# Two matmul groups of an attention state update taken in turn over two quarters of PSUM's partitions, attention's parts given new places, and the expert routing's search and inversion rewritten

### Which function is being tuned?

```python
def reference(x, ...):
    x = x + 0.5 * ffn(layernorm(x), router_w, wg, wu, wd)
    x = x + attn(layernorm(x), ...)
    x = x + 0.5 * ffn(layernorm(x), router_w, wg, wu, wd)
    return x

def attn(x, ...):                       # 8 heads of 32, S is 32 x 32 for each head
    h = rmsnorm(x, ln1_w)
    q, k = l2norm(silu(h @ qw)), l2norm(silu(h @ kw))
    v, beta, g = silu(h @ vw), sigmoid(h @ bw), -exp(A_log) * softplus(h @ aw + dt_bias)
    def step(S, (q_t, k_t, v_t, b_t, g_t)):
        Sg = exp(g_t) * S
        S = Sg + outer(b_t * k_t, v_t - k_t @ Sg)
        return S, q_t @ S
    o = rmsnorm(scan(step), onorm_w) * silu(h @ gw)
    x1 = x + (o @ ow) * 0.5
    return x1 + silu(rmsnorm(x1, ln2_w) @ fcw) @ pw * 0.5

def ffn(x, ...):                        # 8 experts, top 2, capacity 1.25 N / E
    topw, topi = top_k(softmax(x @ router_w.T), 2)
    # each expert keeps its 1280 tokens of greatest weight
    out[token] += weight * (silu(x @ wg[e]) * (x @ wu[e])) @ wd[e]
```

### What was edited?

- In each chunk the matmuls of W times S and of scaled queries times S alternate, and the second writes the PSUM partitions of the quarter two further on (`across`). The later matmuls into bank 7 use the same places, and the two readers of bank 7 (the square on ACT, the scaling on DVE) run as two instructions of 64 partitions each.
- All yields are replaced by numbers on a scale of 3000 a slot, and one weaving goes over all slots together, so that a part can cross the border of a slot. A number under the one before it in the same generator means "right behind it".
- The search's conditional copy becomes a comparison that gives 0 or the bit, and an OR.
- The inversion's two groups of 16 matmuls with 80 columns for each step become one group of 16 with 160 columns; ACT scales the 80-column side in place of the 128-column one.

Core of the diff (other yields of ACT, DVE and POOL are replaced in the same way):

```diff
-def weave(*streams):
-
-    live = [[next(s), k, s] for k, s in enumerate(streams)]
+def weave(streams):
+
+    live = [[start + next(s), k, start, s] for k, (start, s) in enumerate(streams)]
     while live:
         first = min(live, key=lambda t: t[:2])
-        due = next(first[2], None)
+        due = next(first[3], None)
         if due is None:
             live.remove(first)
         else:
-            first[0] = due
+            first[0] = first[2] + due
...
-        cand, least, more, count, quota = per("cand", I32), per("least", I32), per("more", I32), per("count"), per("quota")
+        cand, least, count, quota = per("cand", I32), per("least", I32), per("count"), per("quota")
+        bit = self.bank[:, 6, 0:E].bitcast(I32)
...
-                done(ts(more[:, :], bank[0][:, 0:E], float(CAP), None, ALU.is_ge))
-                done(v.copy_predicated(least[:, :], more[:, :], cand[:, :]))
+                done(ts(bit, bank[0][:, 0:E], float(CAP), float(1 << (BITS - 1 - k)), ALU.is_ge, ALU.mult))
+                done(tt(least[:, :], bit, least[:, :], ALU.bitwise_or))
...
-        is_lo, lo_at = ([sb(f"{n}{u}", [P, P, G], BF16) for u in range(2)] for n in ("is_lo", "lo_at"))
-        is_hi, hi_at = ([sb(f"{n}{u}", [P, COLS, G], BF16) for u in range(2)] for n in ("is_hi", "hi_at"))
+        is_lo, is_hi, at_hi = ([sb(f"{n}{u}", [P, w, G], BF16) for u in range(2)] for n, w in (("is_lo", P), ("is_hi", COLS), ("at_hi", 2 * COLS)))
...
-        tables = [self.bank[:, 5, 0:COLS], self.bank[:, 6, 0:COLS]]
+        tables = [self.bank[:, 5, 0:COLS], self.bank[:, 5, COLS:2 * COLS]]
...
                 need(v, placed, first + n - 1)
-                v.tensor_tensor(is_lo[u][:, :, :], wide[:, :, :], over(lo[:, k, t0:t0 + G], P), ALU.is_equal).then_inc(hot_ready, 1)
-                done(v.tensor_tensor(is_hi[u][:, :, :], wide[:, 0:COLS, :], over(hi[:, k, t0:t0 + G], COLS), ALU.is_equal))
-                v.tensor_tensor(hi_at[u][:, :, :], is_hi[u][:, :, :], over(tile_1[:, t0:t0 + G], COLS), ALU.mult).then_inc(hot_ready, 1)
+                v.tensor_tensor(is_hi[u][:, :, :], wide[:, 0:COLS, :], over(hi[:, k, t0:t0 + G], COLS), ALU.is_equal).then_inc(hot_ready, 1)
+                v.tensor_tensor(is_lo[u][:, :, :], wide[:, :, :], over(lo[:, k, t0:t0 + G], P), ALU.is_equal)
+                v.wait_ge(hot_ready, 2 * (first + n) + 1)
+                v.tensor_tensor(at_hi[u][:, 0:COLS, :], is_hi[u][:, :, :], over(tile_1[:, t0:t0 + G], COLS), ALU.mult).then_inc(hot_ready, 1)
...
-                nc.scalar.activation(lo_at[n % 2][:, :, :], is_lo[n % 2][:, :, :], ACT.Copy, scale=c("place_1")).then_inc(at_ready, 1)
+                nc.scalar.activation(at_hi[n % 2][:, COLS:, :], is_hi[n % 2][:, :, :], ACT.Copy, scale=c("place_1")).then_inc(at_ready, 1)
...
-                for g in range(G):
-                    m = nc.tensor.matmul(tables[0], is_lo[u][:, :, g], hi_at[u][:, :, g], start=n == g == 0, stop=n == STEPS - 1 and g == G - 1, skip_group_check=True)
                 nc.tensor.wait_ge(at_ready, first + n + 1)
                 for g in range(G):
-                    m = nc.tensor.matmul(tables[1], lo_at[u][:, :, g], is_hi[u][:, :, g], start=n == g == 0, stop=n == STEPS - 1 and g == G - 1, skip_group_check=True)
+                    m = nc.tensor.matmul(self.bank[:, 5, 0:2 * COLS], is_lo[u][:, :, g], at_hi[u][:, :, g], start=n == g == 0, stop=n == STEPS - 1 and g == G - 1)
                 m.then_inc(placed, 1)
...
+            across = lambda ch: part((ch + NC // 2) % NC)
+            halves = [(slice(P // 2 * i, P // 2 * (i + 1)), slice(P // 2 * (1 - i), P // 2 * (2 - i))) for i in range(2)]
...
-                    yield 23
+                    yield 2510
...
-                    yield 26
+                    yield 2934
...
-                        yield (0, 2)[i]
+                        yield (-258, 371)[i]
...
-                    yield 7
+                    yield 1194
...
-                    yield 18
+                    yield 2273
...
-                    yield 20
+                    yield -362
...
-                    yield 4
+                    yield 526
...
-                    yield 5
+                    yield -500
...
-                        yield (8, 13, 17, 21)[ch]
+                        yield (-4122, 1798, 2194, 2479)[ch]
                         if ch == 0:
                             pe_.wait_ge(W_ready, n + 1)
                             pe_.wait_ge(qgT_ready, n + 1)
                         need(pe_, S_ready, 4 * n + ch if ch else 4 * (n - 3))
-                        for k in range(2):
-                            m = pe_.matmul(bank[part(ch), 5, k * P:(k + 1) * P], WT[:, k, part(ch)], S[b][:, k, :], start=False, stop=True, skip_group_check=True)
-                        m.then_inc(WS_mm, 1)
                         if ch == 0:
                             pe_.wait_ge(*freed[7])
                         for k in range(2):
-                            m = pe_.matmul(bank[part(ch), 7, k * P:(k + 1) * P], qgT[u][:, k, part(ch)], S[b][:, k, :], start=k == 0, stop=False, skip_group_check=True)
+                            w = pe_.matmul(bank[part(ch), 5, k * P:(k + 1) * P], WT[:, k, part(ch)], S[b][:, k, :], start=False, stop=True, skip_group_check=True)
+                            m = pe_.matmul(bank[across(ch), 7, k * P:(k + 1) * P], qgT[u][:, k, part(ch)], S[b][:, k, :], start=k == 0, stop=False, skip_group_check=True)
+                        w.then_inc(WS_mm, 1)
                         m.then_inc(qS_mm, 1)
-                        yield (11, 15, 19, 21)[ch]
+                        yield (1353, 2167, -2943, -5709)[ch]
                         pe_.wait_ge(us_ready, 4 * n + ch + 1)
                         pe_.wait_ge(*freed[6])
                         for hd in range(H):
...
                         m.then_inc(kU_mm, 1)
                         freed[6] = (S_ready, 4 * n + ch + 1)
                     freed[5] = (us_ready, 4 * (n + 1))
-                    yield 21
+                    yield 1588
                     pe_.wait_ge(Bc_ready, n + 1)
                     for hd in range(H):
                         for ch in range(NC):
-                            m = pe_.matmul(bank[part(ch), 7, hd * HD:(hd + 1) * HD], Bc[u][part(ch), hd, :], us[part(ch), hd * HD:(hd + 1) * HD], start=False, stop=True, skip_group_check=True)
+                            m = pe_.matmul(bank[across(ch), 7, hd * HD:(hd + 1) * HD], Bc[u][part(ch), hd, :], us[part(ch), hd * HD:(hd + 1) * HD], start=False, stop=True, skip_group_check=True)
                     m.then_inc(o_mm, 1)
...
-                    yield 1
+                    yield 84
...
-                    yield 3
+                    yield 468
...
-                    yield 9
+                    yield 1225
...
-                                yield (12, 12, 14, 16)[2 * k2 + f // 2]
+                                yield (1558, 1558, 1848, 2190)[2 * k2 + f // 2]
...
-                                yield (22, 22, 24, 25)[f // 2]
+                                yield (2508, 2508, 84, -650)[f // 2]
...
-                    yield 6
+                    yield 960
...
-                    yield 10
+                    yield 1524
...
-                        yield (9, 13, 13, 16)[ch]
+                        yield (545, 1763, 1763, 2813)[ch]
...
-                    yield 16
+                    yield -567
...
-                    sc.activation(os_[:, :], bank[:, 7, 0:D], ACT.Square).then_inc(o_square, 1)
+                    for to, frm in halves:
+                        e = sc.activation(os_[to, :], bank[frm, 7, 0:D], ACT.Square)
+                    e.then_inc(o_square, 1)
...
-                        yield (9, 12, 15, 21)[ch]
+                        yield (549, 1232, 1441, 1961)[ch]
...
-                    v.tensor_tensor(o3, bank[:, 7, 0:D].rearrange("p (h k) -> p h k", k=HD), over_hd(ro[:, :]), ALU.mult).then_inc(o_used, 1)
+                    for to, frm in halves:
+                        x = v.tensor_tensor(o3[to], bank[frm, 7, 0:D].rearrange("p (h k) -> p h k", k=HD), over_hd(ro[:, :])[to], ALU.mult)
+                    x.then_inc(o_used, 1)
...
+                streams = []
                 for s in range(-13, TILES + 2):
+                    start = s * 3000
                     now = [(name, n) for name, n in (("route", s - 2), ("back2", s - 1), ("back1", s), ("blocks", s), ("front", s + 8), ("head", s + 13)) if 0 <= n < TILES]
-                    streams = [stages[name](n) for name, n in now if name in stages]
+                    streams += [(start, stages[name](n)) for name, n in now if name in stages]
                     if "chain" in stages and (s + 9) % B == 0 and 0 <= (s + 9) // B < TILES // B:
-                        streams.append(stages["chain"]((s + 9) // B))
+                        streams.append((start, stages["chain"]((s + 9) // B)))
                     if "solve" in stages and 0 <= (s + 4) // B < TILES // B:
```

(89 more changed lines are left out.)

28 lines of the change are left out of this document (11 added, 17 removed).

### Where does the old version spend its time?

The page is one execution under the profiler, slowest core; times in us unless marked ns, Lnnn a source line. Parts: engine busy times, 40 slices in busy tenths (PEclk is TensorE's granted clock), DMA queues, the critical chain, the costliest instruction groups (busy, mean ns, idle before and its releaser), DMA issues. The chain is left out here.

```text
span 3594.3 us, 92537 instructions
## 1 busy us (share of the span) xinstructions
PE 3206.2 (89%) x37956; PEld 2829.4 (79%) x37956; DVE 2453.4 (68%) x5225; ACT 1333.9 (37%) x2912; POOL 1653.6 (46%) x1800
## 2 busy tenths in 40 slices
PE   8159999999946999999999999999982599999998
PEld 8149999999923777777777777777772499999998
DVE  6765666666437878877878888877746666666664
ACT  2013333333322444454445444454440133333333
POOL 2205555555245555555555555554112055555552
PEclk9999999999966999999999999999995599999999
DMA  6502332222100000000000000000001023222221
GB/s 200 170 0 78 68 68 67 66 66 54 25 18 8 14 20 20 16 20 20 16 20 20 16 20 18 16 14 14 14 17 41 3 77 69 68 66 66 66 54 25
DMA packets 122626, 154.36 MB, mean 43 GB/s; under 512 B 27872, under 2 KB 108384, under 8 KB 122080
## 3 DMA queue, kind: packets, MB, share of 16 engines
q1 hardware_dynamic: 82608, 97.03, 8.6%
q0 software_dynamic: 30720, 42.62, 7.4%
q10 hardware_dynamic: 8880, 8.79, 0.7%
HBM read 101.34 MB, written 55.45 MB: 44 GB/s over the span
## 5 line engine op out<-in xcount | busy, mean ns | idle before, releaser
L666 DVE TENSOR_TENSOR act_low<-th,act 128x512 fp32r<-128x512 f32 x320 | 393.2, 1229 | 223.6 <-ACT act L643 223.6
L643 ACT ACTIVATE act<-th 128x512 fp32r<-128x512 f32 x320 | 202.4, 632 | 631.1 <-DVE th L663 631.1
L566 PE MATMUL bank<-dT,wg 128*128 128x256 f32 x1280 | 368.6, 288 | 3.0 <-DVE dT_low L650 3.0
L566 PE MATMUL bank<-wd,act 128*128 128x256 f32 x1280 | 360.5, 282 | 2.1 <-DVE act_low L666 1.8
L566 PE MATMUL bank<-dT_low,wg 128*128 128x256 f32 x1280 | 361.1, 282 | 0.0
L566 PE MATMUL bank<-dT,wu_low 128*128 128x256 f32 x1280 | 360.9, 282 | 0.0
L566 PE MATMUL bank<-dT,wg_low 128*128 128x256 f32 x1280 | 360.6, 282 | 0.0
L566 PE MATMUL bank<-dT_low,wu 128*128 128x256 f32 x1280 | 360.6, 282 | 0.0
L566 PE MATMUL bank<-wd_low,act 128*128 128x256 f32 x1280 | 360.4, 282 | 0.0
L566 PE MATMUL bank<-dT,wu 128*128 128x256 f32 x1280 | 360.1, 281 | 0.0
L566 PE MATMUL bank<-wd,act_low 128*128 128x256 f32 x1280 | 359.4, 281 | 0.0
(11 more groups left out here) (266 smaller groups left out, 8611.5 us busy)
## 6 DMA issues: line engine op xcount, KB each, us to landing
stage<-in_wg SPq DMA_DIRECT2D x16, 1024.0 KB, 4.9
stage<-in_wu SPq DMA_DIRECT2D x16, 1024.0 KB, 4.9
stage<-in_wd SPq DMA_DIRECT2D x16, 1024.0 KB, 5.0
x<-in_x SPq DMA_DIRECT2D x16, 512.0 KB, 5.4
tmp_xn<-xn ACTq DMA_DIRECT2D x16, 512.0 KB, 5.7
x<-tmp_x SPq DMA_DIRECT2D x64, 128.0 KB, 2.0
out<-x SPq DMA_DIRECT2D x64, 128.0 KB, 2.0
tmp_xn<-xn SPq DMA_DIRECT2D x64, 128.0 KB, 2.8
```

Source lines behind the costliest of these rows:

```text
L566: m = nc.tensor.matmul(out, left[x].bitcast(F32R), right[y].bitcast(F32R), start=first and n == 0, stop=last and n == 2)
L643: nc.scalar.activation(act_[par][0][:, 2 * r:2 * r + 2, :].rearrange("p f w -> p (f w)").bitcast(F32R), th[q][:, :], ACT.Copy).then_inc(ac ...
L666: v.tensor_tensor(rest.bitcast(F32R), th[q][:, :], lead, ALU.subtract).then_inc(act_ready, 1)
```

### What were the times without the change?

| what | value |
|---|---|
| median of 3 runs | 3598.28 us (3596.3 to 3598.54) |
| profiled execution, its own time | 3596.09 us |
| its span in the trace | 3594.3 us |
| PE busy over the span | 3206.2 us (89%) |
| DVE / POOL / ACT busy | 2453.4 (68%) / 1653.6 (46%) / 1333.9 us (37%) |
| stretch 1300 to 2600 us (attention's steady part): PE, DVE, POOL, ACT busy | 1273.55, 1033.82, 673.16, 628.32 us |
| stretch 2700 to 2800 us (second search): PE, DVE busy | 21.55, 70.78 us |

### What was expected?

PE, busy 98% of attention's steady part, sets the pace; searches and inversions are serial chains. Attention 64, search 17 and inversion 30 us sum to 111 us, so 3487 us; expected 3485 us, range 3425 to 3545 us.

### Did it help?

The edit saved 1.6% of the run time.

The kernel after takes 3537.44 us (median of 4 runs, 3536.77 to 3540.45) against 3598.15 us before: 60.7 us less, ratio 0.9836 (95% interval 0.9824 to 0.9848). The profiled spans differ by 58.8 us (3594.3 and 3535.5).

| stretch | before, us | after, us | difference |
|---|---|---|---|
| first and second search | 93.6, 92.8 | 93.2, 92.6 | -0.6 |
| end of search to end of inversion, first and second | 60.9, 60.9 | 59.5, 59.4 | -2.9 |
| attention: start to the first inverse (TT), the ramp | 166.7 | 134.5 | -32.2 |
| attention: first to 16th inverse | 1444.1 | 1415.7 | -28.4 |
| attention: 16th inverse to the second search | 113.8 | 118.2 | +4.4 |

The account below looks back on a forecast made before the run.

Parts of the forecast that it names:

- "same": Whole kernel: the outcome of about unchanged time, given 0.02, against faster 0.94 and slower 0.04.
- Different quarters run side by side: Attention's state matmuls: two quarters in turn take 0.55 us a chunk in place of 1.0, gaining up to 0.45 us.
- Chunks 2 and 3 turn their gain into waiting for us: Attention: chunks 2 and 3 have no other work before kc times us, so what they gain becomes waiting.
- 1.0 us a tile, times 64 tiles, 64 us: Attention's state matmuls: about 1.0 us a tile is left as gain; 64 tiles give 64 us.
- The new places count as zero, give or take 30 us: Order of work in the kernel: the new places add nothing to the sum, give or take 30 us.
- Inversion, 30 us: Inversion: 16 matmuls of twice the columns shorten the 5.2 us step; eight steps, twice, save about 30 us.
- the bound of 2.9 to 3.6 us a step: Inversion: a step should take 2.9 to 3.6 us, bounded by DVE's 1.2 + 0.8 + 0.8 us or by PE.
- Attention as a whole, 64 us: Attention: 64 us saved from the state matmuls, with the new places counted as zero.
- The way to the other side, 128 us back by waits: Attention's state chain: PE waits for ACT and DVE two microseconds more a tile, giving 128 us back, ending at 3615 us.

### Why was the prediction right, and where it was not?

The kernel became faster, as forecast, by 60.7 us in place of 113. The measured 3537.44 us lie inside the range of 3425 to 3545 us, near its slow end, and that took luck: the prediction counted the new places as zero, and without the 32 us that they save in the ramp (attention's start to its first inverse; there is one inverse for four tiles) the time would have been about 3570 us, an estimate. With the matmuls alone changed the kernel took 3565.11 us. The kernel is 1.6% faster; if "same" is read as within 2%, this is "same", to which the prediction gave 0.02.

The main cause of the gain is in attention, 56.2 of 58.8 us of the span, and it has two parts. The two groups of state matmuls run side by side, because they now write different quarters of PSUM's partitions: a chunk's eight passes (the instructions of its two groups) take 0.56 us in place of 0.99, and from the first to the 16th inverse attention takes 28.4 us less (4.4 us are lost again behind it). And the new places shorten the ramp from 166.7 to 134.5 us.

- **Different quarters run side by side: right.** The prediction read it from line 918, whose 16 passes rotate over four quarters in 0.65 us, and put a chunk's eight passes at 0.55 us; they took 0.56. With both groups in one quarter and all else as in the kernel after, a chunk took 0.99 us and the kernel 76 us more. The Trainium skill, "TensorE: Matmul & The Clock Gate", Part 3 (packing small matmuls), says that outputs at different multiples of 32 PSUM partitions land in different column groups of the array and run at the same time. By that rule, the trace agrees: passes in two quarters start within 0.01 us.
- **Chunks 2 and 3 turn their gain into waiting for us: right.** Here "us" is the tile of that name, which ACT copies out of PSUM. PE waited for it 0.46 us in each of the two chunks, 0.92 us in every tile of tokens. Moving two parts of the last MLP product into these gaps removed the waits but raised a wait of 0.85 us a tile for og, the normalised and gated output, and the kernel was 0.6% slower; moving one part made it 10 to 11 us faster. The work that covers one wait had been covering another.
- **1.0 us a tile, times 64 tiles, 64 us: the mechanism right, the term too large.** Two chunks at the 0.45 us that the prediction itself gives are 0.9 us a tile and not 1.0. With the matmuls alone changed, the pitch of the steady part fell by 0.71 us and the kernel by 30 to 32 us. In that run's trace, from the first to the 16th inverse it gained 29.7 us; ramp and end gained nothing (2.3 and 1.6 us more). Multiplying by all tiles was the mistake: a saving on one engine counts where that engine paces, and PE was 98% busy in the steady part before, but 59% in the ramp and 89% in attention's last 100 us.
- **The new places count as zero, give or take 30 us: the missing term.** The ramp became 32.2 us shorter, and with the places alone changed 31.5 us. Before, PE transposed the next tile's h, waited 0.7 us, made its small matmul for beta and decay and only then its q and k product; after, the small matmul comes behind it. The heads of the first tiles come every 3.7 us in place of 6.8, which gives 13 us, and the pitch of a tile behind them falls from 16.9 to 14.2 us on average, which gives 19 us. A part of the latter is TensorE's clock: before, the four q and k matmuls took 3.7 to 3.8 us in seven of eight tiles, at a granted clock of 0.50, the lower of its two levels, and 1.96 us in the one tile in which it was 1.00; after, they took 2.1 to 2.8 us in all tiles but the first. Which part of the new order does it was not tried, and the clock's share was not measured apart. In the steady part the places alone cost 18.3 us with the old matmuls and 1.3 us with the new ones (1414.4 and 1415.7 us from first to 16th inverse), so the two parts of the change do not add up. What makes the pitch longer with the old matmuls stays open.
- **Inversion, 30 us: wrong, 2.9 us.** The step that failed is the bound of 2.9 to 3.6 us a step, from which the cost of columns was left out; a step took 4.73 us. A matmul took 0.153 us for 80 columns and 0.298 us for 160, at either granted clock, and the columns lay 32 bytes apart. With the 160 side by side it took 0.147 us, so the layout made the 0.298. For 80 columns it is less clear: a load of weights took 0.148 us there and would set nearly the same pace. The Trainium skill, "SBUF — State Buffer", Door 1, says that reads pay for each new line of 16 bytes; by that rule a step of 32 bytes pays at every element. The trace agrees as far as it can: 0.298 against 0.147 us.
- **Attention as a whole, 64 us: nearly the measured 56, by luck.** Two errors cancel here, the matmuls at about twice what they gave and the ramp at nothing.
- **The way to the other side, 128 us back by waits: it took 1.0 us a tile and not 2**, 0.92 of it in the waits for ACT's copy, which the sum had already counted.

### What carries over to other kernels?

Matmuls with few output rows that follow one another belong in different quarters of PSUM's partitions, and the saving is worth its time only in the stretch where TensorE paces. Before merging matmuls into wider ones, divide the present time by columns and by instructions and look at the step between columns in memory. An instruction that stalls while another engine runs may only be first in the line: ask what the one behind it will do. Laying a matmul's columns side by side moves the wide steps to whoever writes them, and here the writers lost more than TensorE gained (46 us slower).

### What did the runs show of the hardware?

- bf16 matmuls with the moving operand's columns 32 bytes apart took 0.153 us for 80 columns and 0.298 us for 160, at a granted clock of 0.50 as at 1.00; with the 160 columns side by side 0.147 us. A load of weights took 0.148 us, so only the 0.298 us is surely the columns'.
- A bf16 write of 1280 elements at steps of 320 bytes took 5.87 us on DVE (0.82 us side by side) and 5.97 us on ACT (1.36 us). Both engines wrote into the same tile at the same time, so what each would take alone is not shown.
- Of small DVE instructions beside POOL's casts, the conditional copy (before) and the one-input instruction from SBUF to SBUF (after) stretched to 4.2 and 4.05 us; comparisons and ORs that read PSUM stayed at 166 to 175 ns, and the reduction of count, from SBUF, at 685 to 689 ns. The two instructions of 2.04 us and 1.70 us seen after ended within 0.02 us of a POOL instruction's end.
